# TensorE's wait for gathered rows in a relational graph layer: the batch's own number, or a number loaded from a table

**Trace summary.** The page is one execution under the profiler, slowest core; times in us unless marked ns, Lnnn a source line. Parts: engine busy times, 40 slices in busy tenths (PEclk is TensorE's granted clock), DMA queues, the critical chain, the costliest instruction groups (busy, mean ns, idle before and its releaser), DMA issues. The chain is left out here.

```text
span 7708.1 us, 94962 instructions
## 1 busy us (share of the span) xinstructions
PE 4123.5 (53%) x24278; PEld 3517.7 (46%) x24286; DVE 3701.9 (48%) x8361; ACT 1044.2 (14%) x2174; POOL 4627.9 (60%) x4811
## 2 busy tenths in 40 slices
PE   1045835666667788587676733334433335555554
PEld 0023625555555577466676532333333333445543
DVE  8999776666655577634343322222222222223223
ACT  1000002222223433211111100000000001111111
POOL 4777767777720100067777477776677773776771
PEclk6555556666689799766666766666766665777777
DMA  2000003333354100122222222222222221222220
GB/s 68 10 2 2 2 4 103 105 104 107 107 148 157 34 0 0 49 76 52 52 52 52 99 52 52 52 52 59 95 52 52 52 52 42 58 58 53 57 58 24
DMA packets 422755, 443.79 MB, mean 58 GB/s; under 512 B 313857, under 2 KB 330329, under 8 KB 422421
## 3 DMA queue, kind: packets, MB, share of 16 engines
q0 software_dynamic: 152688, 264.85, 13.7%
q1 hardware_dynamic: 261033, 124.92, 6.0%
q10 hardware_dynamic: 8928, 52.83, 1.8%
HBM read 340.09 MB, written 108.53 MB: 58 GB/s over the span
## 5 line engine op out<-in xcount | busy, mean ns | idle before, releaser
L1988 POOL DMA_INDIRECT Y_rows<-scratch_Y,rel_rows x2352 | 2260.3, 961 | 1501.9 <-DMA scratch_Y<-Y_window 785.3
L2105 PE MATMUL acc<-Y_rows,onehot 128*128 x5040 | 980.2, 382 | 1461.3 <-SPq L1938 1430.0
L2105 PEld LDWEIGHTS acc<-Y_rows,onehot 128*128 128x128 f32 x5040 | 946.0, 293 | 1489.5 <-issue 1489.5
L2037 DVE TENSOR_SCALAR onehot<-col,loc,edge_weight 128x128 f32<-128x128 f32 x2520 | 667.5, 366 | 1571.7 <-PE acc L2105 1571.5
L2216 POOL DMA_INDIRECT T_rows<-scratch_T,dir_rows x784 | 757.3, 966 | 340.9 <-issue 246.8
L915 POOL DMA_INDIRECT scratch_rec<-scatter_recs,scatter_rows x782 | 778.8, 996 | 250.1 <-issue 231.2
L1334 POOL DMA_INDIRECT Q_rows<-scratch_Q,rows x806 | 766.0, 950 | 267.4 <-issue 224.5
L1486 PE MATMUL psum_h<-PN,onehotT 128*128 x1612 | 522.6, 465 | 406.4 <-ACT attr_termsT L1441 212.0
L1486 PEld LDWEIGHTS psum_h<-PN,onehotT 128*128 128x128 f32 x1612 | 423.6, 322 | 471.0 <-issue 434.1
L2308 PE MATMUL acc<-w1e_wide,attrT 112*128 112x128 f32 x1568 | 304.6, 352 | 370.1 <-DVE messages L2238 340.1
L2308 PEld LDWEIGHTS acc<-w1e_wide,attrT 112*128 112x128 f32 x1568 | 268.9, 256 | 396.4 <-DVE messages L2238 352.0
(11 more groups left out here) (459 smaller groups left out, 6564.5 us busy)
## 6 DMA issues: line engine op xcount, KB each, us to landing
scratch_c<-c_gamma ACTq DMA_DIRECT2D x62, 832.0 KB, 3.7
c_in<-scratch_c SPq DMA_DIRECT2D x62, 832.0 KB, 4.5
scratch_Y<-Y_window SPq DMA_DIRECT2D x75, 512.0 KB, 2.6
Y_rows<-scratch_Y,rel_rows POOLq DMA_INDIRECT x2352
slots<-scratch_rec SPq DMA_DIRECT2D x806, 2.0 KB
Q_rows<-scratch_Q,rows POOLq DMA_INDIRECT x806
T_rows<-scratch_T,dir_rows POOLq DMA_INDIRECT x784
scratch_rec<-scatter_recs,scatter_rows POOLq DMA_INDIRECT x782
```

Source lines behind the costliest of these rows:

```text
L1988: nc.gpsimd.indirect_dma_start(rows[:, to, :], None, table, bass.IndirectOffsetOnAxis(ap=K["rel_rows"][:, t:t + 1], axis=0))\
L2037: made = nc.vector.tensor_scalar(oh[:, h, u, :], K["col"][:, 0:P], loc[:, t], K["weight"][:, t], ALU.is_equal, ALU.mult)
L2105: added = nc.tensor.matmul(ps[:, ds(win[u], P)], oh[:, h, u, :], rows_f[:, ds(at[u], F)], start=False, stop=True, skip_group_check=True)
```

**Timings so far.**

| | before |
|---|---|
| median of 3 runs | 7691.26 us (7686.6 to 7691.88) |
| the profiled execution's own time | 7709.82 us |
| its span, first to last instruction | 7708.1 us |
| mean granted clock of TensorE | 0.679 of full speed |
| GpSimd busy | 4627.9 us, 60% |
| TensorE matmuls busy | 4123.5 us, 53% |
| VectorE busy | 3701.9 us, 48% |
| gathers of layer 2 (L1988), 2352 | 2260.3 us busy, 961 ns each; idle ahead of them 1501.9 us |
| adding matmuls of layer 2 (L2105), 5040 | 980.2 us busy; idle ahead of them 1461.3 us, of which 1430.0 us ended by SyncE's line 1938 |

**Reference program.**

```python
dst = minimum((3125 * uniform(...) ** 2.0), 99999)     # many edges go to low nodes; then sorted by dst

def rgcn_conv(x, src, dst, etype, W, root, bias):       # n = 3125 nodes, r = 8 relations
    msg = x[src]
    seg = dst * r + etype
    sums = segment_sum(msg, seg, num_segments=n * r)
    cnt = segment_sum(ones, seg, num_segments=n * r)
    h = (sums / maximum(cnt, 1.0)[:, None]).reshape(n, r, -1)
    return einsum('nrf,rfo->no', h, W) + x @ root + bias

u = relu(rgcn_conv(x, ..., W1, root1, b1))
u = relu(rgcn_conv(u, ..., W2, root2, b2))
return rgcn_conv(u, ..., W3, root3, b3)
```

**Modification.** VectorE makes a sixth row of the table of runs: for each run, the number of the gathered batch that holds its tile, plus one (tile times 4682, shifted right by 16, is the tile divided by 14). The row goes to DRAM and back with the others. Before each batch of runs TensorE loads the number of the batch's last run into a register and waits until `landed` has reached it, in place of the batch's own number plus one (28 at most).

```diff
--- before.py
+++ after.py
@@ -832,8 +832,8 @@
         ohk = m.sb("onehot_key", [P, 2, COLS * (NKEY + NW)], BF16)
         keys_of = lambda parts, h, n, keys: ohk[0:parts, h, 0:n * keys].rearrange("p (t k) -> p t k", k=keys)
         dst_keys = lambda h: ohk[:, h, CS * NW:2 * CS * NW].rearrange("p (t k) -> p t k", k=NW)
-        tab = m.sb("tile_rows", [P, 3, 5, 2 * BG])
-        tabI = m.sb("tile_rows_i", [P, 3, 5, 2 * BG], I32)
+        tab = m.sb("tile_rows", [P, 3, 6, 2 * BG])
+        tabI = m.sb("tile_rows_i", [P, 3, 6, 2 * BG], I32)
         tmp = (m.sb("tile_i", [P, NW], I32), m.sb("tile_f", [P, 6, NW]), m.sb("tile_m", [P, 2 * BG, NW - 1]),
                m.sb("tile_r", [P, 3, 2 * BG]))
         run_no, run_i = m.sb("run_no", [P, 2 * BG]), m.sb("run_i", [P, 2 * BG], I32)
@@ -882,7 +882,7 @@
             n = 0
             for g, (name, at, rows, width) in enumerate((("tab0", 0, T0 // BODY, BODY), ("tab1", 0, HP // (2 * BG), 2 * BG),
                                                          ("tab1", HP, HP // (2 * BG), 2 * BG))):
-                for j in range(5 if g else 3):
+                for j in range(6 if g else 3):
                     sp.dma_start(d[name][j, at:at + rows * width].rearrange("(p t) -> p t", t=width),
                                  tabI[0:rows, g, j, 0:width]).then_inc(S["tables_out"].sem, 16)
                     n += 1
@@ -1098,6 +1098,10 @@
                     step(nc.vector.scalar_tensor_tensor(to[:, row, :], to[:, row, :], -float(around), tile, ALU.mult, ALU.add))
                     step(nc.vector.tensor_scalar(to[:, row, :], to[:, row, :], float(F), None, ALU.mult))
 
+                step(nc.vector.tensor_scalar(run_i[:, :], tile, 4682.0, None, ALU.mult))
+                step(nc.vector.tensor_single_scalar(run_i[:, :], run_i[:, :], 16, ALU.arith_shift_right))
+                step(nc.vector.tensor_scalar(to[:, 5, :], run_i[:, :], 1.0, None, ALU.add))
+
                 step(nc.vector.tensor_scalar(run_no[:, 0:4], col[:, 0:4], float(QP), K["row"][:, 0:1], ALU.mult, ALU.add))
                 runs_at(nc, step, found, run_no[:, 0:4], tmp[2], tile[:, 0:4], window[:, 0:4])
                 step(nc.vector.tensor_scalar(K["half_tile"][:, h, :], tile[:, 0:4], float(h * HT), None, ALU.add))
@@ -1260,6 +1264,11 @@
     regs = [eng.alloc_register(name=f"some_{Memory.made}_{u}") for u in range(n)]
     eng.load(regs, row[:, ds(at, n)])
     return [eng.snap(r, donate=True, min_val=0, max_val=top) for r in regs]
+
+
+def batches_needed(eng, tab, b):
+
+    return eng.value_load(tab[5:6, ds(b * BP + BG - 1, 1)], min_val=1, max_val=HT // BG)
 
 
 def clear_acc(nc, K, psum):
@@ -2100,7 +2109,7 @@
                     win = some_offsets(pe, tab[1:2, :], b * BP, BG, (NW - 1) * P)
                     at = some_offsets(pe, tab[3:4, :], b * BP, BG, (SLOTS - 1) * F)
                     need(pe, S["onehot_made"], b + 1, l * n)
-                    need(pe, S["landed"], (min(k, gathers - 1) if isinstance(k, int) else k) + 1, (2 * l + half) * gathers)
+                    pe.wait_ge(S["landed"].sem, batches_needed(pe, tab, b) + (2 * l + half) * gathers)
                     for u in range(BG):
                         added = nc.tensor.matmul(ps[:, ds(win[u], P)], oh[:, h, u, :], rows_f[:, ds(at[u], F)], start=False,
                                                  stop=True, skip_group_check=True)
@@ -2453,7 +2462,7 @@
     }
     for name, shape in scratch.items():
         d[name] = nc.dram_tensor(f"scratch_{name}", shape, F32).ap()
-    for g, shape in ((0, [3, T0]), (1, [5, T1])):
+    for g, shape in ((0, [3, T0]), (1, [6, T1])):
         d[f"tab{g}"] = nc.dram_tensor(f"scratch_tab{g}", shape, I32).ap()
     d["pairs"] = nc.dram_tensor("scratch_pairs", [2, PAIRS], I32).ap()
     with Memory(nc) as top:
@@ -2466,7 +2475,7 @@
             ("in_half0", [P, P], F32), ("in_half1", [P, P], F32), ("valid", [P, NW], F32),
             ("W_l1T", [P, F], F32), ("gamma0", [P, F], F32), ("beta0", [P, F], F32), ("floor", [P, F], F32),
             ("stat", [P, 1, F], F32), ("one", [P, 1], F32), ("dinv", [P, NWP], F32),
-            ("tab0", [3, T0 // B * BP], I32), ("tab1", [5, T1 // BG * BP], I32),
+            ("tab0", [3, T0 // B * BP], I32), ("tab1", [6, T1 // BG * BP], I32),
             ("half_tile", [P, 2, 4], I32), ("half_base", [P, 2, 4], F32), ("loc0", [P, T0], F32), ("loc1", [P, T1], F32),
             ("pair_tile", [P, PC], I32), ("pair_base", [P, 2, PC], F32),
             ("inv_count", [P, NKEY], F32), ("deg", [P, NW], F32), ("deg_f", [P, NW], F32), ("out_deg", [P, NW], F32),
```

**Outcome.** Change in run time: -0.17%.

The changed kernel took 7676.66 us, median of 20 runs (7669.62 to 7681.53); the kernel before, run beside it, 7690.42 us, median of 20 (7684.98 to 7694.8). The ratio is 0.9983 with a 95% interval of 0.9976 to 0.9989: faster by 13.8 us, and by 0.11% to 0.24%. The range forecast held it and the direction was right; the gain forecast was 22 us.

What follows compares the result with a forecast made beforehand. GpSimd's gathers were taken to set the pace, TensorE mostly idling for landed batches in later rounds. Savings of 14.6, 4.8 and 4.8 us (24.2), less about 1.5 and 1 us of costs, net 22: 7669 us, range 7661 to 7684.

Steps and rivals of the forecast that it cites:

- From which batch on it works: Each round's second half: from about batch 23 one gathered batch fewer is enough; in the first half nothing moves.
- Later rounds, 4.8 us each: Ends of second and third rounds: two batches follow the last landing, not three, saving 4.8 us each (third an estimate).
- First round, 14.6 us: First round's end: one batch and its 9.6 us picking go before the last landing; 24.3 us become 9.7, 14.6 saved.
- The register load, "hidden in idling, about 1 us in all": TensorE, before each batch: one register load, hidden in idling except in the tails, costing about 1 us in all.
- the sum of the forecast, 24.2 us ahead of costs: Ends of the three rounds: savings of 14.6, 4.8 and 4.8 us, together 24.2 before the added costs.
- The table's row, 1.5 us: Making the tables: six VectorE steps of 0.18 us, near 1.5 us with their waits and the wider tables.
- The rival named, 7693 us: TensorE: load costs 2 us a batch or first-round picking stays late; 14.6 lost, costs 12; same 0.28, slower 0.04.

**Why the gain was right in kind and too large in size.**

**Main cause, shown.** Each of the three rounds ends with batches of adding matmuls that wait for the last gathered rows; the change leaves two of them behind that landing where there were three. The time from the issue of the last gather to the last adding matmul fell from 28.2 to 20.3 us in the first round, from 17.5 to 13.2 in the second and from 17.4 to 13.0 in the third, 16.6 us in all. Of these, 3.1 us go back to a gather of the third round that VectorE now holds up (below), and by an estimate from the rows of the sorting stage one to two to the table's new row; 13.8 us (8.5 to 18.5 by the interval) were measured. With the register load and the table's row alone and the old wait, the kernel took 7688.5 us beside 7685.9 of the kernel before: the gain is the earlier wait's and nothing else's. The gathers' own length, 990 us a round, gave nothing: 2974.0 us in the three rounds before, 2975.0 after (and 2966.5 with the load and the old wait, so a few us of such a sum differ from trace to trace).

**From which batch on it works: right.** By the distribution of `dst` about batch 23 of the second half (counted from 0) was said to need one gathered batch less, and no batch of the first half. In the changed kernel the batch at 4195.35 still waits for SyncE, and the next at 4210.88, batch 23, doesn't.

**Later rounds, 4.8 us each: right for the tails.** One batch less behind the last landing measured 4.3 and 4.4 us, and 4.5 and 5.0 with the waits as constants. With the change in these two rounds alone the kernel was 7.7 us faster by the medians, in an interval that just reaches none (ratio 0.9983 to 1.0001).

**A cost that was not in the forecast: 3.1 us in the third round.** TensorE's earlier adding also lets VectorE go on earlier. Its adding of the bias to 128x3200 numbers (3.49 us) stood behind the last gather and now stands among the last gathers, and the gather beside it took 4.05 us in place of 0.95. In all four kernels with an earlier wait in this round a gather takes 3.3 to 4.1 us and ends 0.8 us after that instruction; in the two with the old wait none takes over 1.1. Of the third round's 4.4 us, 1.3 are left.

**First round, 14.6 us: mis-sized, the step that failed.** It took for granted that the batch ahead of the last two would run as soon as its rows had landed, a whole gathered batch earlier, and its picking of relation weights with it. But TensorE in this round has a batch and a picking to do for each gathered batch of 17.7 us (14 gathers of 0.96 us with 0.30 us between them), and needs 15.3 us for them, 16.2 with the load. From batch 22 (at 4195.35) to the last landing (about 3.9 us after the last issue at 4281.23, so 4285.1) are 89.8 us, and six such periods take 96.8 us, to 4292.13. To be on time it would have had to need 15.0 us a batch. So TensorE came 7.0 us late, and 14.6 - 7.0 = 7.6 us were left; 7.8 were measured. With fewer matmuls in the picking, about 13.5 us a batch, TensorE was on time and this tail was 13.2 us, as in the other rounds.

**The register load, "hidden in idling, about 1 us in all": wrong.** The load adds 0.66 us of idle time ahead of a batch and 0.9 us to a batch's period in the first round, where TensorE sets its own pace. It is hidden only while TensorE waits for rows. It lengthened the three tails by 3.4 us in all with the old wait, and in the first round it takes from the slack of 2.4 us a batch (17.7 - 15.3) by which TensorE has to catch up: in the second half of that round TensorE waits for landed rows again from batch 11 on in the kernel before, and only from batch 20 on in the changed one. With the same waits written as constants, without load or row, the first tail was 14.5 us, and the kernel 23.8 us faster than before (ratio 0.9971, 0.9960 to 0.9983). Its tails are 23.2 us shorter than before in all: the sum of the forecast, 24.2 us ahead of costs, nearly holds for a wait whose count costs nothing. The load took back 6.6 us of tails (23.2 - 16.6), the row some more ahead of the rounds; by the medians, whose intervals overlap, the two cost 10 us of 24. The forecast had 2.5 us for them, and no row of the kernel before showed the load's price.

The Trainium skill, "Runtime: NRT & Kernel Launch", section "Instruction fetch mechanics", gives about 200 ns for a register loaded by TENSOR_LOAD, of loads from HBM. An estimate carried over from there to a load from SBUF would be 0.2 us a batch; this load shows 0.66 us ahead of a batch, and the measurement decides.

**The table's row, 1.5 us: about right.** In the changed kernel its three steps take 0.18 us each, 0.64 us with the pauses (from 1043.75 to the next step at 1044.39), once for each half, and SyncE issues 15 DMAs of the tables in 6.22 us in place of 13 in 5.34. How much of it is on the path that sets the end was not settled; it is 1.3 us if VectorE alone counts.

**The rival named, 7693 us: did not come, but half of its mechanism did.** It wanted a load of 2 us a batch and a picking wholly behind the last landing. The load was 0.9 us a batch, and the last two batches, behind that picking, started 7.0 us after the landing (4292.13 against 4285.1), where a picking wholly behind it would have cost 9.6 us and the batch ahead of it too.

The issue of the last gather is only the start of a tail: in the kernel before, GpSimd's record of the first round's last gather ends at 4291.17, and the adding that waits for it starts at 4294.09, 2.9 us later. By the Trainium skill, "Perfetto Trace Analysis", section "DMA Instruction — SWDGE (GPSIMD)", the record of such a DMA ends when its descriptors are written and not when the data are there; the trace agrees, with these 2.9 us.

**What to carry to other kernels.**

Relaxing a wait that asks for more than it needs is worth the work that no longer stands behind the last event: count the batches that follow the last landing before and after. A consumer that gets permission earlier gains only as fast as it can catch up, so compare its own period with the producer's (here 15.3 or 16.2 us against 17.7, over the six batches from 22 to 28) before crediting a whole batch. Ask too what else the earlier work sets free: here VectorE's adding of the bias, which then held up a gather for 3.1 us. A count loaded into a register for each batch lengthens the consumer's period, and where slack is short this adds up from batch to batch: constants and loop bounds, where the data allow them, took 23.2 us off the tails in place of 16.6.

**What the hardware showed beyond that.**

A single one-element register load for each batch cost TensorE 0.66 us of idle time, whether the wait behind it used the number or not. The 0.92 us of idle time that stood there before are not the whole price of the two loads of 14 registers: with a picking of one matmul for seven tiles the idle time ahead of a batch was 3.7 us, so the picking's last matmuls (3.15 us) had most likely covered part of it. The period of a batch grew by more than the idle time, 0.88 us. TensorE's granted clock over the same stretch of the first round was 0.63 of full speed with the load and 0.67 without, so between its two levels of 1.2 and 2.4 GHz it spent somewhat more of the time at the lower one. Busy time of each engine in that stretch, in the kernel before and then in the changed kernel (the clock stands behind the five engines):

```profile
core 0: us, PE busy (x) PEld busy (x) DVE busy (x) ACT busy (x) POOL busy (x), PEclk, DMA share, GB/s
3382.00:3504.00 122.00, 93.20 (x560) 88.62 (x560) 55.09 (x247) 18.10 (x32) 92.64 (x96) 0.67 0.20 52
```

```profile
core 0: us, PE busy (x) PEld busy (x) DVE busy (x) ACT busy (x) POOL busy (x), PEclk, DMA share, GB/s
3382.00:3504.00 122.00, 89.69 (x523) 85.06 (x523) 48.50 (x220) 17.94 (x31) 92.75 (x97) 0.63 0.20 52
```

By these rows TensorE's matmuls are busy 76.4% of a period of 15.27 us before, 11.7 us, and 73.5% of one of 16.15 us after, 11.9 us: the same matmuls take 0.2 us a batch longer, which is the rest of the 0.88. That it is the lower clock is likely and was not tested.

VectorE's adding of two operands in SBUF (128x3200 float32, 3.49 us) held up the indirect DMA that GpSimd was to issue beside it: in four traces that gather's record ended 0.82 to 0.84 us after VectorE's instruction. In the changed kernel VectorE's making of 14 one-hot matrices (3.68 us from 6390.69) ran beside gathers too, and those took no more than 1.05 us.
